# Sum over destinations in a graph network kernel: columns visited in pairs, one comparison for both one-hots

## The chip, the cores and the metric

The kernel runs on one core of a Trainium2 chip. The metric is the device time of one execution in microseconds (us); a time quoted for a kernel is the median of several executions. Five engines work side by side and meet through semaphores: PE (TensorE, matrix products), DVE (VectorE), ACT (ScalarE), POOL (GpSimd, here mostly issuing indirect DMAs) and SP (SyncE, issuing plain DMAs).

## What is computed

A stack of four graph layers over 1250 nodes with 768 features and 20000 edges, sorted by destination. The stage that the change touches is the second half of the relational layer L1:

```python
agg  = segment_sum(x[src], edge_type * n + dst, N_REL * n)
cnt  = segment_sum(ones, edge_type * n + dst, N_REL * n)
mean = agg.reshape(N_REL, n, -1) / maximum(cnt, 1)[..., None]
h1   = einsum('rni,rio->no', mean, W_rel) + x @ W_root + b_rgcn
xw   = h1 @ W_gcn          # the next stage, "L1"
```

The kernel computes `x @ W_rel[r]` for the nodes that relation r needs, writes these rows to a table `messages` in device memory, and then, per edge, fetches its row, scales it by 1/count and adds it at the edge's destination. This last step is the "sum over destinations".

## The kernel before

**Tiles and columns.** Destinations are cut into NT = 10 tiles of 128 nodes. The 20000 sorted edges stand in 157 columns of 128. A tile visits the columns that hold an edge of it, so a column on a border is visited twice. Counted from the sorted destinations, the ten tiles need 51, 22, 17, 14, 13, 11, 11, 10, 9 and 8 columns, 166 in all. The loop goes by quads of 4 columns, so the tiles visit 52, 24, 20, 16, 16, 12, 12, 12, 12 and 8: 184. `ctl_quad` holds the running count of quads; `visits[t]` are its values in registers.

**Steps of one visit.**
- POOL (L796) issues an indirect DMA that fetches 128 rows of 768 floats from `messages` into one of LAND = 8 slots of `y_ring` (part of `land`). It runs in rounds of 16 visits, so 12 rounds, 192 fetches; a fetch into a slot waits on `ylow` until the visit 8 earlier is done with the slot. Once in 8 fetches it copies 8 indices (L781).
- SP (L595) waits for each landing and passes it on as `yready`. After the last of the 192 it goes on to load the weights of the next stage into `w_raw`, which is the same memory as the slots.
- ACT (L1045) writes the weighted row, rounded to the matmul format, as the high part into `xw` (8 slots), and signals `yhigh`. It waits until PE is done with that slot (`ymm`).
- DVE makes the one-hot matrix edge to destination (L1531, 128x128, into `visit_hot`, 4 slots, waiting on `ymm` for PE's product 4 visits earlier), then the low part, weighted row less high part, in two halves of 384 (L1534), and signals `ylow`.
- PE waits on `ylow` and makes 4 matmuls (L1787): the one-hot against the high and the low part, in two halves of 384 columns each, added up in PSUM. It signals `ymm`.

**Around the visits of a tile.** PE first makes the root product of the tile (36 matmuls, L1577, from `h_t`), then transposes the next tile (6, L1568), then takes the visits. DVE takes the visits of tile t, then makes the low part of the next tile's transposes (`turn_low`, 3 operations of L1081), waits until PE is through with tile t and adds the bias (L1541), and only then starts on the visits of tile t+1. The order on each engine is the order of the code; each engine has one in-order queue.

Of the kernel before, what the change touches and what calls it, by code (L numbers as in the profile page):

```python
# [5 lines left out]
P = 128  # L6
# [14 lines left out]
QUAD = 4  # L21
DUO = 2
LAND = 8
RING = 4
# [150 lines left out]
def gnn_stack(nc, A, out):  # L175
# [42 lines left out]
    with ExitStack() as ctx:  # L218
# [26 lines left out]
        QMAX = NT * (ECP // QUAD)  # L245
        edge_words = 3 * ECP
# [9 lines left out]
        ctl_quad = sb("ctl_quad", [1, NT + 1], I32)  # L256
        ctl_col = sb("ctl_col", [1, NT], I32)
# [19 lines left out]
        visit_hot = agg_w[:, 0, 0:QUAD, :]  # L277
# [132 lines left out]
        def column(c0, q, q0, k, last=ECP - 1):  # L410

            return nc.s_assert_within(c0 + q * QUAD + k - q0 * QUAD, 0, last,
                                      skip_runtime_bounds_check_because="a tile's quads end within the padded columns")
# [8 lines left out]
        def landed(q, k):  # L422

            return y_ring[:, ds(q % 2 * QUAD + k, 1), :].rearrange("p a d -> p (a d)")

        def part(a, q, k):

            return y_part[:, a, ds(q % 2 * QUAD + k, 1), :].rearrange("p a d -> p (a d)")

        def visit_bounds(eng):  # L430

            return [eng.value_load(ctl_quad[0:1, t:t + 1], min_val=0, max_val=QMAX) for t in range(NT + 1)]

# [193 lines left out]
        def _(pool):  # L627
# [158 lines left out]
            with pool.Fori(0, rounds) as i:  # L786
                for u in range(2):
                    pool.wait_ge(Q.staged, i * 2 + (u + 1))
                    pool.sem_inc(turn_taken, 1)
                    for b in range(LAND):  # L790
                        pool.wait_ge(Q.ylow, i * (2 * LAND) + (u * LAND + b + 1))
# [10 lines left out]
        def _(act):  # L802
# [257 lines left out]
        def _(dve):  # L1060
# [270 lines left out]
            def one_hots(t, q0, q1, c0):  # L1331
                with dve.Fori(q0, q1) as q:
# [106 lines left out]
            def count_rounds():  # L1439

                link(dve.tensor_scalar(mv[0:1, 0:1], ctl_quad[0:1, NT:NT + 1], float(2 * LAND // QUAD - 1), None, ALU.add))
                link(dve.tensor_copy(ctl_half[0:1, 1:2], mv[0:1, 0:1]))
                link(dve.tensor_scalar(ctl_half[0:1, 1:2], ctl_half[0:1, 1:2], 2, None, ALU.arith_shift_right))
# [71 lines left out]
            for t in range(NT):  # L1515
                at = nc.s_assert_within(visits[t] * QUAD, 0, VMAX - ECP, skip_runtime_bounds_check_because="the list has room for all tiles")
# [4 lines left out]
            dve.sem_inc(Q.ylow, LAND)  # L1521
# [296 lines left out]
```

## Time and profile before

| what | us |
|---|---|
| median of 3 executions | 2637.85 (2626.13 to 2646.14) |
| the profiled execution: device time | 2617.63 |
| the profiled execution: span from first to last instruction | 2615.8 |
| of it, the sum over destinations: from the first low part to the last bias addition's start | 1564.7 to 1842.4, so 277.7 |
| busy in the whole span: PE / DVE / ACT / POOL | 2306.6 / 1519.9 / 1068.4 / 943.2 |

The span is one execution; the times of the other executions lie up to 1.1% above it. The table says that PE is the busiest engine over the whole program. The stage in question takes a tenth of the span, and there the engines stand in another relation, which the rows below show.

### The profile page before, as it was taken

The page shows a single profiled execution, that of the slowest core. Times are in us where ns is not written, and L with a number is a line of the kernel's source. Part 1 is how long each engine was busy: PE and PEld are TensorE (multiplying, and loading weights), DVE is VectorE, ACT ScalarE, POOL GpSimd, SP SyncE. Part 2 cuts the span into 40 slices and gives each one's busy share as a digit, 9 for nine tenths or more (in the row PEclk, how much of TensorE's full clock was granted, in tenths as well). Part 3 has the DMA queues.
Part 4 walks back from the last instruction along what each step waited for, and adds up shares of the span by engine and source line. Part 5 has one row for each costly group of instructions (what it writes and reads, how often), then busy time and mean ns, then how long its engine had stood idle before and what let it go on. Part 6 is the DMA issues. An engine that isn't in the chain of part 4 may idle for free.

```text
span 2615.8 us, 50347 instructions
## 1 busy us (share of the span) xinstructions
PE 2306.6 (88%) x12981; PEld 2156.6 (82%) x13015; DVE 1519.9 (58%) x2783; ACT 1068.4 (41%) x1833; POOL 943.2 (36%) x1124
## 2 busy tenths in 40 slices
PE   3677899869999999999999987888698979979899
PEld 1355689869999999999999985677697979978899
DVE  6665577654434344444433439988446776678534
ACT  4212422323444344444433436666232455357421
POOL 4766200025555555565555548776100000000000
PEclk9999999989999999999999999999899989989899
DMA  6000105345655565665665558877302010011103
GB/s 211 21 0 0 45 18 219 138 151 187 204 193 179 196 203 189 200 199 188 193 193 192 181 194 275 273 256 250 132 30 91 11 43 0 12 61 60 49 12 107
DMA packets 122475, 350.50 MB, mean 134 GB/s; under 512 B 30519, under 2 KB 31499, under 8 KB 122357
## 3 DMA queue, kind: packets, MB, share of 16 engines
q1 hardware_dynamic: 79973, 219.37, 24.1%
q0 software_dynamic: 42448, 130.46, 16.4%
q8 instruction: 27, 0.44, 0.1%
q14 instruction: 27, 0.22, 0.0%
HBM read 261.33 MB, written 92.26 MB: 135 GB/s over the span
## 4 chain that ended last, share of the span: by engine, by line
PE 59%; DMA 13%; DVE 10%; issue 8%; ACT 4%; DVEq 2%; SPq 2%; POOL 1%; ACTq 1%; POOLq 0%
PE ps L1577 36%; PE ps L1646 13%; DMA messages<-land 6%; DMA land<-in_L_gnn_W_rel 4%; PE ps L1712 4%; PE ps L1568 4%; DMA land<-messages,stage 1%; PE ps L1787 1%; DVE xw L1534 1%; DVE h_act L1162 1%; DVE w_a L1075 1%; DVE land L1175 1%; DVE land L1228 1%; SPq L556 1%; DVEq L1534 1%
## 5 line engine op out<-in xcount | busy, mean ns | idle before, releaser
L1577 PE MATMUL ps<-w_a,h_t 128*128 128x384 f32 x4968 | 924.7, 343 | 9.7 <-DVE h_t L1081 6.7
L1577 PEld LDWEIGHTS ps<-w_a,h_t 128*128 128x128 f32 x4968 | 878.4, 190 | 15.8 <-issue 6.1
L1646 PE MATMUL ps<-xw,agg_w 128*128 128x384 f32 x2500 | 461.5, 345 | 36.2 <-DVE agg_w L1184 30.6
L1646 PEld LDWEIGHTS ps<-xw,agg_w 128*128 128x128 f32 x2500 | 449.6, 194 | 44.6 <-issue 39.2
L1479 DVE TENSOR_TENSOR h_t<-ps,h_t 128x256 fp32r<-128x256 f32 x408 | 172.2, 422 | 532.1 <-ACT h_t L1008 529.3
L1577 PE MATMUL ps<-xw,h_t 128*128 128x384 f32 x2448 | 444.6, 339 | 0.1
L1577 PEld LDWEIGHTS ps<-xw,h_t 128*128 128x128 f32 x2448 | 421.9, 188 | 0.4 <-issue 0.4
L1008 ACT ACTIVATE h_t<-ps 128x256 fp32r<-128x256 f32 x408 | 156.6, 384 | 533.9 <-PE ps L1577 412.0
L701 POOL DMA_INDIRECT stage<-slot_table,stage x171 | 179.3, 1049 | 223.2 <-DMA stage<-inv_table,stage 181.2
L796 POOL DMA_INDIRECT land<-messages,stage x192 | 204.5, 1065 | 78.7 <-issue 48.0
L1568 PE MATMUL ps<-ident,land 128*128 128x128 f32 x1122 | 160.1, 281 | 74.5 <-DVE land L1088 40.7
L1534 DVE SCALAR_TENSOR_TENSOR xw<-land,table,xw x368 | 209.7, 610 | 12.8 <-ACT xw L1045 10.2
L1045 ACT ACTIVATE xw<-land,table x184 | 171.4, 937 | 104.4 <-SPq L595 78.4
L1787 PE MATMUL ps<-xw,agg_w 128*128 x736 | 172.0, 363 | 45.0 <-DVE xw L1534 44.9
L1568 PEld LDWEIGHTS ps<-ident,land 128*128 128x128 f32 x1122 | 136.2, 145 | 87.1 <-issue 24.0
L690 POOL DMA_INDIRECT h_act<-h_table,stage x139 | 144.1, 1037 | 156.3 <-DMA h_table<-h_act 82.1
L701 POOL DMA_INDIRECT stage<-inv_table,stage x171 | 178.2, 1042 | 59.0 <-issue 55.6
L1787 PEld LDWEIGHTS ps<-xw,agg_w 128*128 128x128 f32 x736 | 123.2, 191 | 91.2 <-issue 91.0
L666 POOL DMA_INDIRECT marks<-ones,stage x157 | 165.4, 1054 | 77.7 <-POOL stage L657 37.0
L817 ACT ACTIVATE h_t<-ps 128x256 fp32r<-128x256 f32 x153 | 58.6, 384 | 246.8 <-PE ps L1577 174.4
L1712 PE MATMUL ps<-land 128*128 128x512 bf16 (+1 forms) x519 | 113.5, 358 | 43.8 <-DVE land L1343 41.7
L1081 DVE TENSOR_TENSOR h_t<-ps,h_t 128x256 fp32r<-128x256 f32 x183 | 73.2, 419 | 122.7 <-ACT h_t L817 122.3
(217 smaller groups left out, 2226.4 us busy)
## 6 DMA issues: line engine op xcount, KB each, us to landing
land<-in_L_gnn_W_rel SPq DMA_DIRECT2D x198, 384.0 KB
messages<-land SPq DMA_DIRECT2D x136, 384.0 KB
land<-x_state SPq DMA_DIRECT2D x40, 384.0 KB, 3.0
messages<-land SPq DMA_DIRECT2D x9, 1536.0 KB, 16.9
land<-in_L_gnn_W SPq DMA_DIRECT2D x10, 1152.0 KB
x_state<-land SPq DMA_DIRECT2D x30, 384.0 KB, 2.3
adj<-x_state SPq DMA_DIRECT2D x10, 384.0 KB, 3.0
h_act<-x_state SPq DMA_DIRECT2D x1, 3840.0 KB, 15.5
```

Source lines behind the costliest of these rows:

```text
L666: pool.indirect_dma_start(out=marks[k], out_offset=bass.IndirectOffsetOnAxis(stage[:, 4 * u + k:4 * u + k + 1], 0), in_=ones[:, 0:1], in_o ...
L701: pool.indirect_dma_start(out=found[:, a, m:m + 1], out_offset=None, in_=tab, in_offset=bass.IndirectOffsetOnAxis(key_at[:, a, m:m + 1], 0))\
L796: pool.indirect_dma_start(out=y_ring[:, b, :], out_offset=None, in_=messages, in_offset=bass.IndirectOffsetOnAxis(stage[:, u * LAND + b:u ...
L1008: act.activation(h_t[:, 0, 2 * g:2 * g + 2, :], turn_group(g).rearrange("p (k n) -> p k n", k=2), ACT.Copy)\
L1045: act.activation(part(0, q, k), landed(q, k), ACT.Copy, scale=edge_weight[:, ds(j, 1)]).then_inc(Q.yhigh, 1)
L1479: dve.tensor_tensor(h_t[:, 1, 2 * g:2 * g + 2, :], turn_group(g).rearrange("p (k n) -> p k n", k=2), h_t[:, 0, 2 * g:2 * g + 2, :].bitcast ...
L1534: ins = dve.scalar_tensor_tensor(part(1, q, k)[:, h * HF:(h + 1) * HF], landed(q, k)[:, h * HF:(h + 1) * HF], edge_weight[:, ds(j, 1)], pa ...
L1568: ins = pe.transpose(turn_out(k), tile[:, k * P:(k + 1) * P], ident[:])
L1577: ins = pe.matmul(acc(h), h_t[:, a, k, :], w[:, b, k, h * HF:(h + 1) * HF], start=(k == 0 and a == 0 and b == 0), stop=(stop and k == KB - ...
L1646: ins = pe.matmul(ps[:, 2 + 2 * u + h, 0:wide], at, xw[:, c, b, h * HF:h * HF + wide], start=first, stop=last, skip_group_check=True)
L1712: ins = pe.matmul(ps_flat[:, lo:hi], oh[:, k, 0:P], oh[:, k, P + lo:P + hi], start=False, stop=True, skip_group_check=True)
L1787: ins = pe.matmul(acc[h], visit_hot[:, k, :], part(b, q, k)[:, h * HF:(h + 1) * HF], start=False, stop=True, skip_group_check=True)
```

## The change

Visits go by pairs. `ctl_pair` (running count of pairs) is computed in the counting stage by seven small DVE operations, `count_pairs`, between the one-hots of tile 0 and the reciprocal of the first layer norm. The ten tiles then visit 52, 22, 18, 14, 14, 12, 12, 10, 10 and 8 columns: 86 pairs, 172 visits. The rounds of POOL and SP become 11, 176 fetches. DVE makes the two low parts of a pair first and then both one-hots in one operation of 128x2x128; `visit_hot` has two slots, so this operation waits until PE is through with the whole pair before. `ylow` counts three steps per pair (VISITED = 12 per 8 visits), and PE waits once per pair, for the third, and then makes 8 matmuls. POOL's fetch into a slot waits for that visit's low part, as before.

```diff
@@ POOL
-                        pool.wait_ge(Q.ylow, i * (2 * LAND) + (u * LAND + b + 1))
+                        pool.wait_ge(Q.ylow, i * (2 * VISITED) + (u * VISITED + b // DUO * (DUO + 1) + b % DUO + 1))
@@ ACT
-                    for k in range(QUAD):
-                        j = column(first_col[t], q, visits[t], k)
-                        act.wait_ge(Q.yready, q * QUAD + (k + 1))
-                        act.wait_ge(Q.ymm, q * QUAD + (k + 1))
+                    for k in range(DUO):
+                        j = column(first_col[t], q, visits[t], k, group=DUO)
+                        act.wait_ge(Q.yready, q * DUO + (k + 1))
+                        act.wait_ge(Q.ymm, q * DUO + (k + 1))
@@ DVE, counting stage
+            def count_pairs():
+
+                c_p, c_all, c_int = small[0:1, 4, 16:16 + NT], small[0:1, 5, 16:16 + NT], smalli[0:1, 1, 0:NT]
+                link(dve.tensor_scalar(c_p, c_n, float(DUO - QUAD), None, ALU.add))
+                link(dve.tensor_copy(c_int, c_p))
+                link(dve.tensor_scalar(c_int, c_int, 1, None, ALU.arith_shift_right))
+                link(dve.tensor_copy(c_p, c_int))
+                link(dve.tensor_tensor_scan(c_all, c_p, c_p, 0.0, ALU.add, ALU.max))
+                dve.memset(ctl_pair[0:1, 0:1], 0)
+                link(dve.tensor_copy(ctl_pair[0:1, 1:NT + 1], c_all))
             one_hots(0, *quads(dve, 0))
+            count_pairs()
@@ DVE, sum over destinations
-                    for k in range(QUAD):
-                        j = column(first_col[t], q, visits[t], k)
-                        dve.wait_ge(Q.ymm, q * QUAD + (k + 1 + QUAD))
-                        dve.tensor_scalar(visit_hot[:, k, :], iota_n[:, t * P:(t + 1) * P], edge[:, 0, ds(j, 1)], None, ALU.is_equal)
-                        dve.wait_ge(Q.yhigh, q * QUAD + (k + 1))
+                    for k in range(DUO):
+                        j = column(first_col[t], q, visits[t], k, group=DUO)
+                        dve.wait_ge(Q.yhigh, q * DUO + (k + 1))
                         for h in range(2):
                             ins = dve.scalar_tensor_tensor(part(1, q, k)[:, h * HF:(h + 1) * HF], landed(q, k)[:, h * HF:(h + 1) * HF],
                                                            edge_weight[:, ds(j, 1)], part(0, q, k)[:, h * HF:(h + 1) * HF].bitcast(F32),
                                                            ALU.mult, ALU.subtract)
                         ins.then_inc(Q.ylow, 1)
+                    j = column(first_col[t], q, visits[t], 0, ECP - DUO, group=DUO)
+                    dve.wait_ge(Q.ymm, q * DUO + LAND)
+                    dve.tensor_tensor(visit_hot, iota_n[:, t * P:(t + 1) * P].unsqueeze(1).broadcast_to([P, DUO, P]),
+                                      edge[:, 0, ds(j, DUO)].unsqueeze(2).broadcast_to([P, DUO, P]), ALU.is_equal).then_inc(Q.ylow, 1)
@@ PE
-                    for k in range(QUAD):
-                        pe.wait_ge(Q.ylow, q * QUAD + (k + 1 + LAND))
+                    pe.wait_ge(Q.ylow, q * (DUO + 1) + (DUO + 1 + VISITED))
+                    for k in range(DUO):
```

On DVE, at the start of the visits of the second tile, this stood in the queue (the rows of two of a quad's four visits; `agg_w` is the memory of `visit_hot`, `xw` that of the parts, ISA rows carry waits and addresses):

```order
L1531 ISA [waits sum_ymm]
L1531 TENSOR_SCALAR agg_w<-iota_n,table 128x128
L1532 REGISTER_ALU
L1534 ISA [waits sum_yhigh]
L1534 ISA x2
L1534 SCALAR_TENSOR_TENSOR xw<-land,table,xw 128x384
L1534 ISA x2
L1534 SCALAR_TENSOR_TENSOR xw<-land,table,xw 128x384
L1530 REGISTER_ALU
L1531 ISA [waits sum_ymm]
L1531 TENSOR_SCALAR agg_w<-iota_n,table 128x128
```

and this stands there now, from the second low part of a pair to the first of the next tile's:

```order
L1547 SCALAR_TENSOR_TENSOR xw<-land,table,xw 128x384
L1547 ISA x2
L1547 SCALAR_TENSOR_TENSOR xw<-land,table,xw 128x384
L1552 REGISTER_ALU
L1553 ISA [waits sum_ymm]
L1553 TENSOR_TENSOR agg_w<-iota_n,table 128x256
L1542 REGISTER_ALU
L1542 COMPARE_AND_BRANCH
L1084 TENSOR_TENSOR h_t<-ps,h_t 128x256 [waits sum_high] x3
L1557 REGISTER_ALU
L1558 TENSOR_TENSOR h_act<-ps,land 128x768 [waits sum_ymm]
```

The wait on PE's products stood ahead of every visit's low part; it now stands behind both low parts of a pair, with the loop's branch right behind the operation that waits.

On PE, behind the transposes of the next tile, one visit was this:

```order
L1787 ISA [waits sum_ylow]
L1787 MATMUL ps<-xw,agg_w 128x384
L1787 ISA
L1787 MATMUL ps<-xw,agg_w 128x384
L1787 ISA
L1787 MATMUL ps<-xw,agg_w 128x384
L1787 ISA
L1787 MATMUL ps<-xw,agg_w 128x384
L1784 REGISTER_ALU
L1787 ISA [waits sum_ylow]
```

and the second half of a pair with the end of the loop is this now:

```order
L1804 MATMUL ps<-xw,agg_w 128x384
L1804 ISA
L1804 MATMUL ps<-xw,agg_w 128x384
L1804 ISA
L1804 MATMUL ps<-xw,agg_w 128x384
L1804 ISA
L1804 MATMUL ps<-xw,agg_w 128x384
L1799 REGISTER_ALU
L1799 COMPARE_AND_BRANCH
```

A wait stood ahead of each four matmuls; one stands ahead of eight.

## Rows read from the trace of the kernel before

**Rows 1.** Busy time, first tile's visits: us; each engine's busy us (instructions); granted clock; DMA.
```profile
1564.00:1637.00 73.00, 53.31 (x217) 36.77 (x216) 67.85 (x158) 49.88 (x57) 58.22 (x58) 0.95 0.86 279
```
**Rows 2.** Waits from 1564 to 1843 us: total us, times, longest.
```profile
PE ps L1787 <- DVE xw L1534: 44.9, 135, 1.4
POOL land L796 <- DVE xw L1534: 22.1, 13, 2.2
...
DVE agg_w L1531 <- PE ps L1787: 16.0, 9, 1.9
```
**Rows 3.** Timeline over the visits of the fourth tile (16 visits): start, us, engine, line.
```profile
1700.06 1.07 DVE L1081 TENSOR_TENSOR h_t<-ps,h_t 128x256 fp32r<-128x256 f32 x3
...
1700.29 0.98 PE L1787 MATMUL ps<-xw,agg_w 128*128 x4 [0.30 <-DVE xw L1534]
...
1701.31 0.96 DVE L1541 TENSOR_TENSOR h_act<-ps,land 128x768 f32<-128x768 f32 x1 [0.18 <-PE ps L1787]
...
1702.18 0.28 DVE L1531 TENSOR_SCALAR agg_w<-iota_n,table 128x128 fp32r<-128x128 uint16 x1
...
1702.38 1.14 DVE L1534 SCALAR_TENSOR_TENSOR xw<-land,table,xw  x2
...
1703.43 0.42 DVE L1531 TENSOR_SCALAR agg_w<-iota_n,table 128x128 fp32r<-128x128 uint16 x1
...
1708.03 3.95 PE L1787 MATMUL ps<-xw,agg_w 128*128 x20
...
1709.15 0.33 DVE L1531 TENSOR_SCALAR agg_w<-iota_n,table 128x128 fp32r<-128x128 uint16 x1 [1.87 <-PE ps L1787]
...
1709.67 1.15 DVE L1534 SCALAR_TENSOR_TENSOR xw<-land,table,xw  x2 [0.19 <-issue]
...
1724.60 1.07 DVE L1081 TENSOR_TENSOR h_t<-ps,h_t 128x256 fp32r<-128x256 f32 x3
```
**Rows 4.** The chain that ended last, same place: start, us; DVEq is DVE's sequencer.
```profile
1708.28 2.82 PE ps L1787 x16
...
1717.43 0.06 DVEq L1527
...
1717.73 0.08 DVEq L1531
```
**Rows 5.** Groups of DVE comparisons of two tensors in the counting stage: busy, mean ns.
```profile
L1341 DVE TENSOR_TENSOR land<-iota_n,table 128x512 bf16 x33 | 22.7, 689 | 11.1 <-PE ps L1712 11.1
...
L1343 DVE TENSOR_TENSOR land<-iota_n,table 128x136 bf16<-128x136 uint16 x46 | 13.6, 295 | 0.0
```
**Rows 6.** Timeline, first tile's visits: first low part, slow stretch, two fetches, last end.
```profile
1564.66 1.15 DVE L1534 SCALAR_TENSOR_TENSOR xw<-land,table,xw  x2 [6.68 <-ACT xw L1045]
...
1612.13 6.66 PE L1787 MATMUL ps<-xw,agg_w 128*128 x20 [0.72 <-DVE xw L1534]
...
1632.69 0.95 POOL L796 DMA_INDIRECT land<-messages,stage  x1 [0.30 <-issue]
...
1634.28 1.17 POOL L796 DMA_INDIRECT land<-messages,stage  x1 [0.16 <-POOL stage L781]
...
1635.77 1.08 DVE L1081 TENSOR_TENSOR h_t<-ps,h_t 128x256 fp32r<-128x256 f32 x3
```
**Rows 7.** Timeline from the last tile's start to the next stage's weight load.
```profile
1827.32 1.07 DVE L1081 TENSOR_TENSOR h_t<-ps,h_t 128x256 fp32r<-128x256 f32 x3
...
1842.37 0.96 DVE L1541 TENSOR_TENSOR h_act<-ps,land 128x768 f32<-128x768 f32 x1 [1.16 <-PE ps L1787]
1842.48 0.96 POOL L796 DMA_INDIRECT land<-messages,stage  x1 [0.16 <-issue]
1848.25 0.93 SPq L448 DMA_DIRECT2D land<-in_L_gnn_W_gcn  x2
```
**Rows 8.** Timeline of the counting stage, where the new small operations come in.
```profile
85.15 0.17 DVE L1351 TENSOR_TENSOR seg_max<-att,seg_max 128x10 f32<-128x10 f32 x1
...
87.80 1.01 ACT L943 ACTIVATE h_act<-h_act,seg_max 128x768 f32<-128x768 f32 x1
```

More of the change, by code:

```diff
@@ L23 @@
 LAND = 8
+VISITED = LAND // DUO * (DUO + 1)
 RING = 4
@@ L245, in gnn_stack @@
         QMAX = NT * (ECP // QUAD)
+        DMAX = NT * (ECP // DUO)
         edge_words = 3 * ECP
@@ L256, in gnn_stack @@
         ctl_quad = sb("ctl_quad", [1, NT + 1], I32)
+        ctl_pair = sb("ctl_pair", [1, NT + 1], I32)
         ctl_col = sb("ctl_col", [1, NT], I32)
@@ L276, in gnn_stack @@
         y_part = xw[:, :, 0:LAND, 0:D]
-        visit_hot = agg_w[:, 0, 0:QUAD, :]
+        visit_hot = agg_w[:, 0, 0:DUO, :]
         h_flat = h_act[:].rearrange("p t d -> p (t d)")
@@ L408, in quads, with column @@
             return q0, q1, eng.value_load(ctl_col[0:1, ds(t, 1)], min_val=0, max_val=EC - 1)
-        def column(c0, q, q0, k, last=ECP - 1):
-            return nc.s_assert_within(c0 + q * QUAD + k - q0 * QUAD, 0, last,
+        def column(c0, q, q0, k, last=ECP - 1, group=QUAD):
+            return nc.s_assert_within(c0 + q * group + k - q0 * group, 0, last,
                                       skip_runtime_bounds_check_because="a tile's quads end within the padded columns")
@@ L422, in landed @@
         def landed(q, k):
-            return y_ring[:, ds(q % 2 * QUAD + k, 1), :].rearrange("p a d -> p (a d)")
+            return y_ring[:, ds(q % (LAND // DUO) * DUO + k, 1), :].rearrange("p a d -> p (a d)")
         def part(a, q, k):
-            return y_part[:, a, ds(q % 2 * QUAD + k, 1), :].rearrange("p a d -> p (a d)")
+            return y_part[:, a, ds(q % (LAND // DUO) * DUO + k, 1), :].rearrange("p a d -> p (a d)")
         def visit_bounds(eng):
-            return [eng.value_load(ctl_quad[0:1, t:t + 1], min_val=0, max_val=QMAX) for t in range(NT + 1)]
+            return [eng.value_load(ctl_pair[0:1, t:t + 1], min_val=0, max_val=DMAX) for t in range(NT + 1)]
         def first_columns(eng):
@@ L1439, in count_rounds @@
             def count_rounds():
-                link(dve.tensor_scalar(mv[0:1, 0:1], ctl_quad[0:1, NT:NT + 1], float(2 * LAND // QUAD - 1), None, ALU.add))
+                link(dve.tensor_scalar(mv[0:1, 0:1], ctl_pair[0:1, NT:NT + 1], float(2 * LAND // DUO - 1), None, ALU.add))
                 link(dve.tensor_copy(ctl_half[0:1, 1:2], mv[0:1, 0:1]))
-                link(dve.tensor_scalar(ctl_half[0:1, 1:2], ctl_half[0:1, 1:2], 2, None, ALU.arith_shift_right))
+                link(dve.tensor_scalar(ctl_half[0:1, 1:2], ctl_half[0:1, 1:2], 3, None, ALU.arith_shift_right))
             def agg_first():
@@ L1515, in _ @@
             for t in range(NT):
-                at = nc.s_assert_within(visits[t] * QUAD, 0, VMAX - ECP, skip_runtime_bounds_check_because="the list has room for all tiles")
+                at = nc.s_assert_within(visits[t] * DUO, 0, VMAX - ECP, skip_runtime_bounds_check_because="the list has room for all tiles")
                 if t > 0:
@@ L1520, in _ @@
             dve.sem_inc(Q.ofree, 2)
-            dve.sem_inc(Q.ylow, LAND)
+            dve.sem_inc(Q.ylow, VISITED)
             turn_low(Q, 0)
@@ L1537, in _ @@
                         ins.then_inc(Q.ylow, 1)
+                    j = column(first_col[t], q, visits[t], 0, ECP - DUO, group=DUO)
+                    dve.wait_ge(Q.ymm, q * DUO + LAND)
+                    dve.tensor_tensor(visit_hot, iota_n[:, t * P:(t + 1) * P].unsqueeze(1).broadcast_to([P, DUO, P]),
+                                      edge[:, 0, ds(j, DUO)].unsqueeze(2).broadcast_to([P, DUO, P]), ALU.is_equal).then_inc(Q.ylow, 1)
                 if t < NT - 1:
                     turn_low(Q, t + 1)
-                dve.wait_ge(Q.ymm, visits[t + 1] * QUAD + LAND)
+                dve.wait_ge(Q.ymm, visits[t + 1] * DUO + LAND)
                 dve.tensor_tensor(halves(h_act[:, t, :]), ps[:, t % 2 * 2 + 2:t % 2 * 2 + 4, 0:HF], halves(bias), ALU.add)\
                    .then_inc(Q.ofree, 1)
-            dve.sem_inc(Q.ylow, 2 * LAND)
+            dve.sem_inc(Q.ylow, 2 * VISITED)
             dve.wait_ge(Q.ofree, NT + 2)
```

## The prediction

> **What bounds the kernel now.** The page's busy shares name PE (88% of the span), but they are an average over stages, and the change is in one of them. So the first view to read is the list of waits in the stretch of the sum over destinations. In 279 us PE waited 44.9 us for DVE's low parts, in 135 pieces; DVE waited 16.0 us for PE, in only 9 pieces, one for each border between two tiles [rows 2]. Between the borders, then, DVE sets the pace, and at each border PE does.
>
> The timeline of one tile says how. DVE's one-hot starts 0.20 us before the next low part (1702.18 to 1702.38) and the two low halves take 1.05 us (1702.38 to 1703.43), so a visit takes 1.25 us of DVE with nothing between [rows 3]. A whole tile of 16 visits takes 24.54 us, from one start of the next tile's low parts to the next (1700.06 to 1724.60). In it there is a fixed part: the fifth visit's low part starts at 1709.67, 9.61 us after the tile's start; its 1.06 us and eleven more visits of 1.256 us end at 1724.55, as seen. So a tile of n visits takes 4.39 + 1.256 n [rows 3]. The fixed part is the root product: PE is busy with it and the transposes until 1708.03, DVE gets four visits ahead (four one-hot slots) and then stands still for 1.87 us until the first visit is multiplied [rows 3].
>
> POOL is close behind. A fetch takes 0.95 us and 0.30 us to the next, and once in eight fetches the step is 1.59 us (1632.69 to 1634.28) [rows 6]. That makes (7 x 1.25 + 1.59)/8 = 1.29 us per visit: above DVE's 1.256, but without the fixed part of a tile. In the first tile, with 52 visits, it is POOL's pace that counts: 52 x 1.29 = 67.1 us, and 71.1 us were taken (1564.66 to 1635.77) [rows 6]. In the other tiles POOL has room and waits for DVE's low parts, 22.1 us in 13 pieces [rows 2].
>
> After the last visit there is a tail. The last fetch, which no visit uses, is issued at 1842.48, 0.11 us after the last bias addition begins, and SP starts the next weights only at 1848.25, once it has landed [rows 7]. PE has nothing to do there, so this is on the path.
>
> All times below are measured against the profiled execution (2617.63 us, 20 us under the median of 2637.85); the difference found is then put on the median.
>
> **Fewer visits and fetches: a gain.** 184 visits become 172, 192 fetches 176. What 12 visits are worth is in the tile sums below.
>
> **The one-hots: nearly nothing.** Two slots of 0.20 us go [rows 3]. What comes is one comparison of 256 elements. Comparisons of two tensors took 295 ns with 136 elements and 689 ns with 512 [rows 5], so 1.05 ns per element and 421 ns for 256; a slot is 0.08 us shorter than the recorded time (0.28 against 0.20 [rows 3]), so 0.34 us. A pair is then 2.12 + 0.34 = 2.46 us of DVE against 2.51 for two visits.
>
> **The new wait: a loss on every pair.** The one-hot operation waits for all of the pair before. Behind it on DVE's queue stand the branch and the next pair's low parts. PE's side: a matmul of a run takes 2.82/16 = 0.177 us [rows 4]; four of them end 0.98 us after they start, so the last adds 0.45 [rows 3], and eight take 7 x 0.177 + 0.45 = 1.69. From the end of DVE's operation to PE's start 0.16 us (estimate: the low parts end 0.08 us after 1700.06, when their slot ends, and PE starts at 1700.29), from PE's end to DVE's one-hot 0.15 us (1708.03 + 0.97 to 1709.15) [rows 3]. The loop over both engines is 0.42 + 0.16 + 1.69 + 0.15 = 2.42 us, just under DVE's 2.46. So the wait ends only as the low parts end, and the sequencer can't run ahead. How long it then needs is seen behind the one stalled one-hot: 0.52 us from its start to the low part's (1709.15 to 1709.67), where 0.20 is usual [rows 3]. The branch now stands in this piece; it takes DVE's sequencer 0.30 us (1717.43 to 1717.73) [rows 4] where the step between two visits took about 0.09 us, so 0.73 us. Two pairs follow from each other thus: low parts 2.12, then the stretch from a one-hot over PE to the next release 2.42, then 0.73: 5.27 us, or **2.63 us for a pair**. The bounds: 2.46 if the wait is always over in time, 2.78 if the branch's 0.30 us is lost twice in two pairs. I take 2.63, since the rows give each of its parts.
>
> **The border of two tiles: a loss.** Times from the start of the next tile's low parts. PE starts the root product when eight matmuls are in, not four: 4 x 0.177 = 0.71 us later. Before, the first visit's matmuls started at 7.97 and the stalled one-hot at 9.09; now they start at 8.68 and end four matmuls later, so the second pair's one-hot starts at 9.09 + 0.71 + 0.71 = 10.51. DVE meanwhile does the first pair and the second pair's low parts, so it still reads four landed rows ahead and the fetches are not held longer for it. Third pair's low parts: 10.51 + 0.73 = 11.24. With P pairs a tile takes 11.24 + 2.46 + 2.63 (P - 3) = 13.70 + 2.63 (P - 3). The eight middle tiles have 56 pairs: 8 x 13.70 + 2.63 x 32 = 193.8 us. Before, with 124 visits: 8 x 4.39 + 1.256 x 124 = 190.9. **+2.9 us**; with 2.46 -2.6, with 2.78 +7.7.
>
> **The last tile.** Eight visits both times. Before, 15.05 us from 1827.32 to the addition at 1842.37 [rows 7]. Now 13.70 + 2.63 = 16.33, less 0.63 for the transposes that this tile doesn't have (before, DVE was through 1.16 us ahead of 1842.37, less 0.08, so after 13.81 us, where the formula gives 14.44), plus the eight matmuls until the addition, 0.08 + 0.16 + 1.69 + 0.04 = 1.97 (0.04 from 1701.27 to 1701.31 [rows 3]): 17.67. **+2.6 us** (2.2 to 3.0).
>
> **The first tile.** 26 pairs of 2.63 are 68.4 us, and POOL's pace 67.1 is no longer the larger one. Before, late rows and a stretch at the lower clock brought 71.1. The lower clock, 1.2 GHz, is in a run of 20 matmuls of 6.66 us, 0.333 us each [rows 6]; the stretch's mean was 0.95 [rows 1]. With four one-hot slots this hardly showed; now a pair in it takes about 1 us more, 3 pairs. 68.4 + 3 + a piece of the late rows is 73: **+1.9 us** (-3 if DVE stays within POOL's pace, +6 if every late row comes on top).
>
> **The tail: a gain.** 176 fetches for 172 visits: the last waits for the low part 8 visits earlier, the fourth of the last tile, not for the last visit, and is issued while PE is at the root product of the last tile; it lands long before the end. SP then waits for the addition only: 0.96 us and some 0.4 us. Instead of 5.88 us from the addition's start to the weights (1842.37 to 1848.25) [rows 7] it is 1.4. **-4.5 us** (-4.9 to -4.0).
>
> **The counting stage: nothing.** Seven operations of about 0.2 us (the reciprocal's neighbour took 0.17 [rows 8]), 1.4 us, come ahead of the layer norm's last step. That was done at 85.32, and ACT took it up at 87.80, being busy until then [rows 8]: 2.5 us of cover. Without it the loss would be 1.4.
>
> **The sum.** +2.9 + 2.6 + 1.9 - 4.5 = +2.9 us: 2620.5 for a profiled execution like the one shown, 2640.8 for the median. The terms' bounds reach from -8 to +13.
>
> **What speaks against larger operations.** DVE is not full over the whole stretch: it waits 1.87 us at a border while PE works, and PE waits 44.9 us for it in small pieces [rows 2, 3]. PE now gets eight matmuls at once where it got four, and the forecast prices that with 0.71 us twice at each border and half a hand-over in each pair. The Trainium skill, Perfetto Trace Analysis, Optimizing Scalar/DVE Operations, says that where DVE isn't saturated and causes bubbles on other engines, breaking instructions up may let work complete sooner; the change does the reverse. Taken strictly it would give the time of rival 2, 2660 instead of 2641.
>
> **The rivals.** (1) *Visits alone count.* The new waits stay hidden in every tile, and a visit fewer is worth 1.256 us: -12 x 1.256 - 4.5 = -19.6, 2618.3. For it: DVE's slots are without gaps between borders [rows 3]. Against: the 2.42 us of the loop leave only 0.04. (2) *The hand-over is lost in every pair.* The wait for PE and the refilling of DVE's queue do not overlap, in each pair and not in each second one: 2.46 + 0.73 - 0.34 = 2.85 us; 86 x 0.22 = +19, 2660. (3) *Fetches set the whole stage.* 16 fetches fewer at 1.29 us and the tail: -25, 2613. Against it: POOL waits for DVE in the later tiles [rows 2]. (4) *The lower clock.* PE idles about 0.9 us ahead of each burst where it idled 0.30 [rows 3]; the one slow stretch followed idle time, 0.72 us ahead of the slow run itself [rows 6]. At 1.2 GHz the loop is 0.42 + 0.16 + 7 x 0.333 + 0.5 + 0.15 = 3.56, 0.93 more for each pair, and nothing hides it. If it holds over the first tile that is 26 x 0.93 = +24: 2665; over half of all pairs +40, 2681. It decides, as slower by over 1%, from 25 pairs on. Against it: 1.00 was granted over nearly the whole stage with similar work per us. That the change doesn't do what it says is ruled out by the order of the instructions.
>
> **How the numbers follow.** Forecast 0.54, own range 2632 to 2650. Rival 1: 0.16. Rival 2: 0.13. Rival 3: 0.05. Rival 4: 0.12. The range leaves out rivals 3 and 4: 2617 to 2662. One per cent, 26 us, is about what a measurement of this kernel can tell from no change. Faster by over 1% (under 2611.5): part of rival 3, 0.03. Slower by over 1% (over 2664): rival 4 and a little of rival 2, 0.12. Within: 0.85.
>
> **What the changed profile would show.** Low parts and one-hots in the pattern 4 + 1 with 2.6 us from pair to pair; a small gap behind the one-hot operation, marked as issue; at borders DVE standing about 3 us for PE instead of 1.87; the comparison at 0.42 us; the weights' DMA within 1.5 us of the last addition's start; the granted clock near 1.00. A pair of 2.5 us speaks for rival 1, 2.85 for rival 2, a clock near 0.5 over many pairs for rival 4. The prediction is wrong if a pair isn't 2.5 to 2.8 us, or if the tail stays.

## The result, and the profile after

The changed kernel takes 2645.8 us in the median of 20 executions, the kernel before 2631.74 on the same chips (20 executions): 14.1 us slower in the medians. The ratio over all executions is 1.0059, interval 1.0039 to 1.008, which is 15.5 us (10 to 21). The forecast was 2640.8, within 1%, slightly slower.

The head of the page of the changed kernel shows its span and busy times:

```profile
span 2643.9 us, 49865 instructions
...
PE 2284.3 (86%) x12933; PEld 2153.7 (81%) x12967; DVE 1500.0 (57%) x2668; ACT 1056.4 (40%) x1821; POOL 937.2 (35%) x1106
```

PE, DVE and POOL are all less busy than before (2306.6, 1519.9, 943.2 us), and the kernel is slower: work left, waits came. The span itself can't be compared: in the profiled executions the first low part stands anywhere from 1564.7 to 1598.1 us, over code that is the same but for the few small operations in the counting stage. So all readings below are of the stage, from the first low part to the last bias addition's start, and of the tail, from there to the next weights' DMA:

| us | stage | first tile | eight middle tiles | last tile | tail |
|---|---|---|---|---|---|
| before | 277.7 | 71.1 | 191.5 | 15.0 | 5.9 |
| after | 294.2 | 76.7 | 199.6 | 17.9 | 1.0 |

Stage and tail make +16.4 - 4.9 = +11.5 us of the measured 15.5, inside its interval; from the weights' DMA to the end both take the same (767.6 and 768.3). With stage, tail and end taken off the medians, 1580.5 us are left for the code ahead of the stage before and 1582.3 after, so hardly anything of the loss lies there.

Waits of the changed kernel from 1580 to 1875 us, as in [rows 2]:

```profile
PE ps L1804 <- DVE agg_w L1553: 86.0, 77, 2.0
ACT xw L1048 <- SPq L598: 64.5, 78, 2.7
POOL land L799 <- DVE xw L1547: 53.5, 59, 3.5
ACT xw L1048 <- PE ps L1804: 47.2, 39, 3.4
DVE agg_w L1553 <- PE ps L1804: 27.6, 12, 3.0
POOL land L799 <- issue: 22.0, 66, 1.8
DVE xw L1547 <- ACT xw L1048: 18.0, 18, 8.2
DVE xw L1547 <- issue: 12.0, 29, 0.7
```

PE waits for DVE 86.0 us where it waited 44.9; POOL waits for low parts 53.5 us in 59 pieces, against 22.1 in 13. POOL has room now: fetches no longer set the pace. And DVE's low parts have a wait that named no engine, 12.0 us as "issue" in 29 pieces, against 1.9 us of it before. That is for the most part the gap behind the one-hot operation. The name in such a row is not a safe guide. By the ends of ACT's operations, at 33 of the 46 gaps ahead of a visit's low part (17.3 us) the high part had been ready for over 1 us, also where the row names ACT; at the other 13 (4.5 us) it had ended less than 0.75 us before. The timeline of DVE and PE inside a tile shows the gap:

```profile
1673.24 0.42 DVE L1553 TENSOR_TENSOR agg_w<-iota_n,table 128x256 fp32r<-128x256 uint16 x1
...
1673.85 1.67 PE L1804 MATMUL ps<-xw,agg_w 128*128 x8 [0.79 <-DVE agg_w L1553]
...
1674.18 2.20 DVE L1547 SCALAR_TENSOR_TENSOR xw<-land,table,xw  x4 [0.52 <-issue]
...
1676.30 0.42 DVE L1553 TENSOR_TENSOR agg_w<-iota_n,table 128x256 fp32r<-128x256 uint16 x1
...
1676.64 2.20 DVE L1547 SCALAR_TENSOR_TENSOR xw<-land,table,xw  x4
...
1676.91 1.66 PE L1804 MATMUL ps<-xw,agg_w 128*128 x8 [1.39 <-DVE agg_w L1553]
...
1678.76 0.42 DVE L1553 TENSOR_TENSOR agg_w<-iota_n,table 128x256 fp32r<-128x256 uint16 x1
...
1679.68 2.29 DVE L1547 SCALAR_TENSOR_TENSOR xw<-land,table,xw  x4 [0.51 <-issue]
```

From a one-hot to the low part behind it: 0.94 us (1673.24 to 1674.18), then 0.34 (1676.30 to 1676.64), then 0.92. Pairs take 3.06 and 2.46 us in turn, 2.76 in the mean. No piece says "waits for PE" here, since PE's eight matmuls end each time before DVE is through with its low parts. What differs is how long before: ahead of the one-hot of 1676.30 they end at 1675.52, 0.78 us earlier, and the queue behind the wait is ready in time; ahead of that of 1678.76 they end at 1678.57, 0.19 us earlier, and it is not.

### The profile page after: what moved, and what is told of

The parts are those of the page before. It is cut to its first block, busy times and chain, and to the rows that moved or that the text cites. A ratio compares the mean times of both kernels' runs of the same rounds, so it can differ in the third digit from the quotient of the medians.

```text
span 2643.9 us, 49865 instructions
## 1 busy us (share of the span) xinstructions
PE 2284.3 (86%) x12933; PEld 2153.7 (81%) x12967; DVE 1500.0 (57%) x2668; ACT 1056.4 (40%) x1821; POOL 937.2 (35%) x1106
## 4 chain that ended last, share of the span: by engine, by line
PE 42%; DMA 26%; DVE 10%; issue 9%; SPq 5%; ACT 4%; DVEq 3%; ACTq 1%; POOL 0%; POOLq 0%
PE ps L1594 20%; DMA messages<-land 15%; PE ps L1663 12%; DMA land<-in_L_gnn_W_rel 9%; PE ps L1729 4%; PE ps L1804 3%; PE ps L1585 2%; SPq L559 1%; DMA land<-messages,stage 1%; SPq L573 1%; DVE xw L1547 1%; DVEq L1547 1%; DVE h_act L1165 1%; DVE agg_w L1553 1%; DVE w_a L1078 1%
## 5 line engine op out<-in xcount | busy, mean ns | idle before, releaser
L1663 PEld LDWEIGHTS ps<-xw,agg_w 128*128 128x128 f32 x2500 | 447.3, 193 | 45.0 <-issue 39.3
L799 POOL DMA_INDIRECT land<-messages,stage x176 | 200.7, 1140 | 92.9 <-DVE xw L1547 53.5
L1804 PE MATMUL ps<-xw,agg_w 128*128 x688 | 147.2, 356 | 86.0 <-DVE agg_w L1553 86.0
L1048 ACT ACTIVATE xw<-land,table x172 | 159.9, 937 | 130.3 <-SPq L598 76.7
L1804 PEld LDWEIGHTS ps<-xw,agg_w 128*128 128x128 f32 x688 | 119.3, 192 | 111.3 <-issue 111.3
L1547 DVE SCALAR_TENSOR_TENSOR xw<-land,table,xw x344 | 190.4, 614 | 30.0 <-ACT xw L1048 18.0
```

The lines of the kernel that those rows point to most:

```text
L799: pool.indirect_dma_start(out=y_ring[:, b, :], out_offset=None, in_=messages, in_offset=bass.IndirectOffsetOnAxis(stage[:, u * LAND + b:u ...
L1048: act.activation(part(0, q, k), landed(q, k), ACT.Copy, scale=edge_weight[:, ds(j, 1)]).then_inc(Q.yhigh, 1)
L1547: ins = dve.scalar_tensor_tensor(part(1, q, k)[:, h * HF:(h + 1) * HF], landed(q, k)[:, h * HF:(h + 1) * HF], edge_weight[:, ds(j, 1)], pa ...
L1663: ins = pe.matmul(ps[:, 2 + 2 * u + h, 0:wide], at, xw[:, c, b, h * HF:h * HF + wide], start=first, stop=last, skip_group_check=True)
L1804: ins = pe.matmul(acc[h], visit_hot[:, k, :], part(b, q, k)[:, h * HF:(h + 1) * HF], start=False, stop=True, skip_group_check=True)
```

## The experiments

Every experiment's stage, tail and fetches, read as above (one profiled execution each). Slots are those of the one-hots; fetch is the mean duration of POOL's indirect DMA issue in the stage's stretch of the trace; ratios are to the kernel before, with interval.

| kernel | visits | slots | order on DVE | stage | fetch | ratio |
|---|---|---|---|---|---|---|
| before | 184 | 4 | hot, low | 277.7 | 1.07 | 1 |
| after | 172 | 2 | lows, merged hot | 294.2 | 1.15 | 1.0059 (1.0039 to 1.008) |
| e3 | 184 | 2 | lows, merged hot | 308.2 | 1.15 | 1.0105 (1.007 to 1.0139) |
| e1 | 184 | 4 | lows, merged hot | 284.1 | 1.17 | 1.0045 (1.0014 to 1.0077) |
| e4 | 184 | 4 | merged hot, lows | 296.9 | 1.24 | 1.0067 (1.0032 to 1.0102) |
| e2 | 172 | 2 | hot, low | 313.2 | 1.09 | 1.0109 (1.0071 to 1.0148) |
| e9 | 184 | 4 | hot on two tensors, low | 276.0 | 1.04 | 1.0011 (0.9978 to 1.0045) |
| e7 | 172 | 2 | lows, two hots | 296.0 | 1.11 | 1.0035 (0.9999 to 1.0071) |
| e6 | 184 | 4 | lows, two hots | 283.3 | 1.15 | 1.0011 (0.9976 to 1.0046) |
| e8 | 172 | 4 | hot, low | 264.8 | 1.06 | 0.993 (0.9892 to 0.9967) |
| e10 | 172 | 4 | two hots, lows | 281.6 | 1.22 | 1.0003 (0.9974 to 1.0033) |
| e11 | 172 | 4 | lows, two hots | 278.0 | 1.20 | 0.9977 (0.9946 to 1.0007) |
| e12 | 172 | 4 | lows, merged hot | 266.9 | 1.20 | 0.995 (0.9917 to 0.9983) |

**e3: the order alone.** Each tile keeps its old number of visits; order, merging and slots are the changed ones.

```diff
-                link(dve.tensor_scalar(c_p, c_n, float(DUO - QUAD), None, ALU.add))
-                ...
+                link(dve.tensor_scalar(c_p, c_q, float(QUAD // DUO), None, ALU.mult))
```

> The changed order with the padding of before: the pair counts are twice the quad counts, so 184 visits and 192 fetches again; low parts first, one merged operation, two one-hot slots. Theory A (the hand-over behind the merged operation and the border cost the time, the fewer visits gave some back): middle tiles 8 x 13.9 + 2.76 x 38 = 216 us against 191.6, first tile 77, last 18, tail as before; the stage from the first low part to the last addition takes about 310 us against 277.7 of before and 294.2 of the change, so +33 us, ratio to before 1.0125. Theory B (the 16 fewer visits and fetches matter little, the loss lies outside the stage): the time of the change, ratio 1.006.

Measured: 2665.38 us, stage 308.2. The order with its two slots costs 30 us of stage (310 were expected); the 12 visits fewer of the changed kernel give 14 of them back (308.2 to 294.2; the sum of the prediction has 15). A gain and a loss, not one small effect.

**e1: four slots.** The same with two buffers of one-hots, each for a pair, so the merged operation waits for the pair before the last; two pairs stand in one loop body.

```diff
-        visit_hot = agg_w[:, 0, 0:DUO, :]
+        visit_hot = agg_w[:, 0, 0:2 * DUO, :]
-                with dve.Fori(visits[t], visits[t + 1]) as q:
+                with dve.Fori(visits[t], visits[t + 1], 2) as q:
+                    for p in range(2):
-                    dve.wait_ge(Q.ymm, q * DUO + LAND)
+                        dve.wait_ge(Q.ymm, (q + p) * DUO + (LAND - DUO))
```

> As the order alone (184 visits, low parts first, merged one-hots behind them), but two pairs stand in one loop body and each has its own two one-hot slots, so the merged operation waits for the pair before the last, not for the last. Theory A (what costs is the wait for the pair just ahead): every pair takes 2.46 us, no gap behind the merged operation, middle tiles 185 us; the stage takes about 270 us, ratio to before 0.997. Theory B (what costs is the order, low parts first with eight matmuls in one burst, whatever the slots): about 300 us or more, ratio above 1.006.

Measured: 2656.54 us, stage 284.1, where 270 or 300 were expected. 24 us came back with the slots, the middle tiles being near the old 191.5 (193.8), but the stage is 6 us over before's, not under it. Something in the order costs besides. e1 also holds the price of the hand-over in parts, since only every second pair has the loop's branch behind it. Eight times in e1 a one-hot was held up by PE, each time one without the branch behind it. Two of the eight in DVE's timeline:

```profile
1701.88 0.42 DVE L1551 TENSOR_TENSOR agg_w<-iota_n,table 128x256 fp32r<-128x256 uint16 x1 [0.49 <-PE ps L1803]
1702.57 2.21 DVE L1545 SCALAR_TENSOR_TENSOR xw<-land,table,xw  x4 [0.27 <-issue]
...
1733.03 0.43 DVE L1551 TENSOR_TENSOR agg_w<-iota_n,table 128x256 fp32r<-128x256 uint16 x1 [0.48 <-PE ps L1803]
1733.72 2.21 DVE L1545 SCALAR_TENSOR_TENSOR xw<-land,table,xw  x4 [0.26 <-issue]
```

The low part follows 0.69 us after the one-hot, in all eight, with the high part ready for 2 us or more. That is the hand-over without the branch; in the changed kernel it is 0.97 behind a one-hot held up by PE (10 of 12), with the branch in it. Most other gaps of e1 are no measure of it: there the high part had ended only 0.5 or 0.6 us before.

**e4: merged one-hot first**, four slots, and PE signalled at each low part, as before the change.

```diff
+                        dve.wait_ge(Q.ymm, (q + p) * DUO + (LAND - DUO))
+                        dve.tensor_tensor(visit_hot[:, p * DUO:(p + 1) * DUO, :], ...)
                         for k in range(DUO):
                             ... low part of k, then_inc(Q.ylow, 1)
-                    pe.wait_ge(Q.ylow, q * (DUO + 1) + (DUO + 1 + VISITED))
+                            pe.wait_ge(Q.ylow, (q + p) * DUO + (k + 1 + VISITED))
```

> 184 visits, two pairs in a body, four one-hot slots; the merged operation stands ahead of the pair's low parts, and each visit signals and is multiplied on its own, four matmuls at a time. Theory A: 2.46 us for a pair and nearly the border of before, stage about 278 us, ratio 1.000. Theory B (merging the two comparisons is itself dear): stage above 285 us.

Measured: 2654.5 us, stage 296.9. A miss by some 19 us. Here the fetches on POOL were longest, 1.24 us in the mean. Its timeline on DVE behind a border:

```profile
1751.44 0.42 DVE L1543 TENSOR_TENSOR agg_w<-iota_n,table 128x256 fp32r<-128x256 uint16 x1 [2.94 <-PE ps L1803]
1751.96 2.21 DVE L1549 SCALAR_TENSOR_TENSOR xw<-land,table,xw  x4
```

The merged one-hot was held up and takes 0.42 us as in e1, and yet the low part follows after 0.52 us, as behind a small one-hot in the old order. So it is not the length of the operation that makes 0.69 us in e1.

**e2: pairs and two slots in the old order.**

```diff
                     for k in range(DUO):
+                        dve.wait_ge(Q.ymm, q * DUO + (k + 1 + LAND - DUO))
+                        dve.tensor_scalar(visit_hot[:, k, :], ...)
                         ... low part of k
```

> Pairs with 172 visits and 176 fetches as in the change, but the order of before, one comparison ahead of each visit's low part and a signal for each visit, with two one-hot slots as in the change. Theory A (the number of slots is what holds DVE): DVE is only two visits ahead of PE, the loop one-hot, low part, PE and back takes 2.63 us for two visits, 1.31 for one, and the border lets DVE do two visits instead of four; middle tiles about 200 us, stage about 290, less 4.9 of tail, ratio about 1.003. Theory B (order and merging cost, slots don't): 12 visits fewer at 1.256 us and the tail, -20 us, ratio 0.9925.

Measured: 2661.42 us, stage 313.2, far over what was expected. The timeline of DVE in it:

```profile
1690.37 0.28 DVE L1546 TENSOR_SCALAR agg_w<-iota_n,table 128x128 fp32r<-128x128 uint16 x1
1690.56 1.14 DVE L1549 SCALAR_TENSOR_TENSOR xw<-land,table,xw  x2
...
1691.78 0.28 DVE L1546 TENSOR_SCALAR agg_w<-iota_n,table 128x128 fp32r<-128x128 uint16 x1
...
1692.30 1.15 DVE L1549 SCALAR_TENSOR_TENSOR xw<-land,table,xw  x2 [0.24 <-issue]
1693.37 0.48 DVE L1546 TENSOR_SCALAR agg_w<-iota_n,table 128x128 fp32r<-128x128 uint16 x1
```

Two visits take 3.00 us (1690.37 to 1693.37) where 2.51 is usual: every second one-hot has the 0.52 us behind it that [rows 3] show behind a stalled one. So two slots are as dear in the old order; what the loss hangs on is the buffer, and the new order softens it.

After these four a theory C stood for what was left in e1 and e4: the merged operation reads two tensors, and that lengthens POOL's fetches.

**e9: two inputs, nothing else.** The kernel before, its one-hot written as a comparison of two tensors.

```diff
-                        dve.tensor_scalar(visit_hot[:, k, :], iota_n[...], edge[:, 0, ds(j, 1)], None, ALU.is_equal)
+                        dve.tensor_tensor(visit_hot[:, k, :], iota_n[...], edge[:, 0, ds(j, 1)].broadcast_to([P, P]), ALU.is_equal)
```

> The kernel of before with one edit: each 128x128 one-hot is made by an operation on two tensors (the destination number broadcast along the row) instead of a comparison of one tensor with a scalar. DVE's own time hardly changes (0.29 us against 0.28). Theory C (an operation with two tensor inputs leaves POOL no gap to write its fetches in, between low parts that have two tensor inputs as well): POOL's fetch goes from a median of 0.957 us to about 1.09 us and a mean of 1.15 to 1.23, and the stage from 277.7 us to 288 to 297, ratio 1.004 to 1.007. Without theory C: median 0.96, stage 277 to 280, ratio 1.000.

Measured: 2637.33 us, stage 276.0, fetches as before (1.04 us in the mean, 0.955 in the median). Theory C fell.

**e7 and e6: the change, and e1, without the merging.**

```diff
-                    dve.tensor_tensor(visit_hot, ... [P, DUO, P], ALU.is_equal).then_inc(Q.ylow, 1)
+                    for k in range(DUO):
+                        ins = dve.tensor_scalar(visit_hot[:, k, :], iota_n[...], edge[:, 0, ds(j, 1)], None, ALU.is_equal)
+                    ins.then_inc(Q.ylow, 1)
```

> The change with its merged operation taken apart: two comparisons with a scalar, still behind both low parts and in two slots, one signal for both. The hand-over between DVE and PE stays, DVE's share of it is 0.06 us longer. Theory C: POOL's fetch falls from a median of 1.09 us (mean 1.14) to 0.96 to 0.98, fewer rows come late, the stage is 290 to 297 us against 294.2. Theory A alone: the fetch stays at 1.09, the stage is 297 to 300 us.

> 184 visits, low parts first, two pairs in a body with two one-hot slots each, as the run with two buffers (stage 284.1 us, POOL's fetch median 1.09), but with two comparisons with a scalar instead of the merged operation. Theory C: the fetch's median is 0.96 to 0.98 and the stage 273 to 278 us. If what holds that run back is not the merged operation's two inputs: median 1.09 and stage 284 to 288.

Measured: e7 2646.84 us, stage 296.0 (changed kernel 294.2); e6 2636.92 us, stage 283.3 (e1 284.1). Merging by itself moves nothing that these comparisons can tell. The fetches were long in both (1.11 and 1.15 us in the mean) without any merged operation.

**e8: pairs with four slots in the old order.** Only the number of visits and fetches is the changed one. Since a tile may have an odd number of pairs, the second pair of a loop body stands under a condition.

```diff
-                with dve.Fori(visits[t], visits[t + 1]) as q:
+                with dve.Fori(visits[t], visits[t + 1], 2) as q:
+                    ... pair q: wait as of four slots, hot, low, hot, low; slots 0 and 1
+                    with dve.If(q + 1 < visits[t + 1]):
+                        ... pair q + 1; slots 2 and 3
```

> What the part on fewer visits is worth alone, with nothing else of the change: 172 visits and 176 fetches, order of before (one comparison with a scalar ahead of each low part, a signal for each visit), four one-hot slots; a body holds two pairs, the second under a condition. Theory: 12 visits x 1.256 us = 15 us off the stage, 262.6 us, and the tail falls from 5.9 to 1.0 us: -20 us, ratio 0.9925. If the conditional branches on DVE or PE show: up to 0.3 us for 46 bodies, 276 us, ratio 0.997.

Measured: 2612.22 us against 2632.01, ratio 0.993; stage 264.8, 12.9 under before, tail 0.99. This beats both kernels.

**e10, e11, e12: the new orders on e8.** They part what e1, e4 and e6 had mixed with the old number of visits. Against e8, e10 takes both one-hots first and then both low parts; e11 takes the low parts first and two one-hots behind them, PE signalled once a pair; e12 is e11 with the merged one-hot, so the changed kernel with four slots.

```diff
                     for k in range(DUO):
-                        dve.wait_ge(Q.ymm, ...)
-                        dve.tensor_scalar(visit_hot[:, k, :], ...)
+                        ... (e10: a loop of its own for these two, ahead of the low parts)
                         ... low part of k
+                    ... (e11: two tensor_scalar; e12: one tensor_tensor over both slots)
```

> The kernel of pairs, four slots and the order of before (stage 264.8 us, POOL's fetches 0.956 us in the median), with one edit: both one-hots of a pair come first, each a comparison with a scalar, then both low parts back to back; PE is still signalled visit by visit. Theory G (four low halves back to back on DVE are what lengthens POOL's fetches): fetches of 1.05 us or more in the median, a stage of about 269 us, ratio to the kernel before 0.995. Rival S (the lengthening comes with the release of PE by pairs, not with the grouping): fetches of 0.96 us, a stage of 265 us, ratio 0.993.

> Pairs, four slots, low parts first and both one-hots behind them in two comparisons with a scalar; PE is signalled once a pair. The kernel with quads and this order took 283.3 us for 184 visits; 12 visits fewer at 1.256 us make 268 us. Theory G and rival S both: fetches of 1.05 us in the median; stage 268 us, ratio to the kernel before about 0.994. If the hand-over were lost with four slots too, it would be 290 us.

> The changed kernel with one edit alone: four one-hot slots in place of two, so that the merged one-hot operation waits for the pair before the last. The order, the merging and the count of pairs stay. Theory A (the two-slot wait is what the change loses by): the stage falls from 294.2 us to 284.1 less 12 visits at 1.256 us, 269 us, ratio to the kernel before about 0.994. Rival (the order or the merged operation costs as much by itself): 285 us or more, ratio 1.002.

Measured: e10 2629.61 us, stage 281.6; e11 2626.36, stage 278.0, 10 us over what was expected; e12 2617.46, stage 266.9, before being at 2632.49.

e12 against the changed kernel is one edit (for the four slots two pairs stand in a loop body, the second under a condition, so a branch still follows each one-hot), and it is worth 27 us of stage (294.2 to 266.9): theory A holds, and the ratio turns from 1.0059 to 0.995. 23 of the 27 us are in the eight middle tiles (199.6 to 176.4), 1.6 in the first. Its timeline in a tile:

```profile
1774.57 0.42 DVE L1566 TENSOR_TENSOR agg_w<-iota_n,table 128x256 fp32r<-128x256 uint16 x1
...
1774.90 2.20 DVE L1547 SCALAR_TENSOR_TENSOR xw<-land,table,xw  x4
...
1777.02 0.42 DVE L1553 TENSOR_TENSOR agg_w<-iota_n,table 128x256 fp32r<-128x256 uint16 x1
...
1777.36 2.26 DVE L1560 SCALAR_TENSOR_TENSOR xw<-land,table,xw  x4
...
1779.53 0.42 DVE L1566 TENSOR_TENSOR agg_w<-iota_n,table 128x256 fp32r<-128x256 uint16 x1
```

From a one-hot to the low part 0.33 and 0.34 us, each time: in this stretch the 0.9 is gone. Where PE still holds a one-hot up, as behind a border, 0.85 us are left (1771.59 to 1772.44).

e10 against e8 is one edit too, and there rival S lost: PE is signalled visit by visit, and still the fetches are longer. POOL's groups in the stage, first of e8:

```profile
L799 POOL DMA_INDIRECT land<-messages,stage x172 | 181.5, 1055 | 70.7 <-issue 41.2 <-DVE xw L1549 24.0 <-POOL stage L784 3.3
```

and of e10:

```profile
L799 POOL DMA_INDIRECT land<-messages,stage x170 | 207.6, 1221 | 60.2 <-issue 38.7 <-DVE xw L1551 15.3 <-POOL stage L784 3.4
```

POOL is 26 us busier with the same fetches, and waits for low parts 15.3 us where it was 24.0. The stage is 16.8 us longer. The median fetch is 1.05 us, as theory G had it; the stage went further than expected (269 us), and so did the ratio (0.995). The timeline of e10:

```profile
1798.47 2.20 DVE L1551 SCALAR_TENSOR_TENSOR xw<-land,table,xw  x4
1799.36 2.21 POOL L799 DMA_INDIRECT land<-messages,stage  x1 [0.30 <-issue]
...
1800.98 2.20 DVE L1564 SCALAR_TENSOR_TENSOR xw<-land,table,xw  x4
1801.57 1.66 POOL L784 CAST stage<-land 128x8 int32 x1
```

A fetch that began inside four low halves in a row took 2.21 us, to 1801.57, which is 0.90 after their end (1800.67); the copy of eight indices, 0.20 us long at 1777.90 in e8, took 1.66 us and ended 0.05 after the low halves (1803.23 and 1803.18). What lengthens POOL's work is thus the grouping of the low halves. How DVE holds POOL back is not shown by these runs.

But e12's fetches are as long as e11's and e10's (1.20, 1.20, 1.22 us), and its stage is 11 and 15 us shorter. Where DVE's time goes between the first low part and the last addition shows why. A gap ahead of a low part is put down to a late high part where ACT's operation had ended less than 0.75 us before, and to the start of the queue otherwise; what is missing from a sum are gaps under 0.15 us:

| us | stage | busy | waits for PE | starts of the queue | late high parts |
|---|---|---|---|---|---|
| before | 277.7 | 252.9 | 18.7 | 1.3 | 4.1 |
| after | 294.2 | 234.5 | 37.9 | 17.3 | 4.5 |
| e8 | 264.8 | 238.8 | 21.1 | 1.6 | 2.8 |
| e10 | 281.6 | 240.5 | 24.6 | 1.6 | 13.2 |
| e11 | 278.0 | 239.7 | 16.8 | 4.4 | 16.5 |
| e12 | 266.9 | 235.1 | 14.5 | 3.9 | 11.6 |

All three kernels with four slots and grouped low halves lose 9 to 14 us against e8 to late high parts. e12 has that loss as well, and gets most of it back elsewhere: 7 us fewer of waiting for PE at the borders and 4 us less of work. The four slots took from the changed kernel 23 us of waits for PE and 13 us of starts of the queue; 7 us of late high parts came up in their place. That the late high parts follow from the longer fetches fits all rows, but no run has changed the fetches alone. Why e11 has 5 us more of them than e12 can't be said with one profile of each.

The whole loss in stage and tail is then a sum of three steps: -17.8 us for the fewer visits (e8), +2.1 for the order and the merging with four slots (e12), +27.3 for two slots instead of four, together the +11.5 of the profiles but for rounding.

## Why the prediction was right, and where not

The likeliest case came about, by the mechanism that the prediction gave; its size was off: +11.5 us in the profile for a forecast of +2.9. That 2645.8 us lie in the forecast's own range of 2632 to 2650 is partly luck. The range was set around the 2637.85 us of three executions; around the 2631.74 of twenty it would be 2626 to 2644. The difference of the medians, +14.1, lies between the forecast's +2.9 and the +22 of rival 2, nearer to the latter. The wider range, 2617 to 2662, holds it either way.

- **The new wait.** The pattern of two kinds of pairs is as worked out, and so are the comparison (0.42 us recorded, 421 ns forecast) and eight matmuls (1.67 us; 1.69). The failing step is "the branch ... takes DVE's sequencer 0.30 us ... where the step between two visits took about 0.09 us, so 0.73 us". From the one-hot to the next low part it is 0.90 to 0.98 us, 0.94 as a rule inside a tile and 0.97 where PE held the one-hot up: 0.2 more. e1 parts it. Without the branch it is 0.69, so the branch is worth 0.97 - 0.69 = 0.28 where I had 0.21. The other 0.17 (0.69 - 0.52) is what I left out. It is not the length of the merged operation, since e4 has 0.52 to 0.54 behind it (0.63 once). It lies in the register operations that DVE's sequencer does in between for the low part's addresses: 0.04, 0.16, 0.09 and 0.05 us behind a held-up one-hot before, 0.06, 0.15, 0.23 and 0.06 in e1, and the same 0.15, 0.23 and 0.07 behind the branch in the changed kernel. That they are longer because in the old order the one-hot's own address is worked out ahead of its wait is likely, but not shown. A long pair is then 2.12 + 0.94 = 3.06, and the mean (3.06 + 2.46)/2 = 2.76 in place of 2.63.
- **Borders.** The second pair's one-hot was forecast 10.51 us after the tile's start; it was 10.48 (1693.25 to 1703.73). The stall there is 2.98 us, "about 3" forecast. The third pair's low parts follow 0.97 us later, at 11.45 in place of 11.24. The row names ACT, but the high part had been ready for 7 us, so this too is the start of the queue. The rows:

```profile
1693.25 1.08 DVE L1084 TENSOR_TENSOR h_t<-ps,h_t 128x256 fp32r<-128x256 f32 x3
...
1703.73 0.43 DVE L1553 TENSOR_TENSOR agg_w<-iota_n,table 128x256 fp32r<-128x256 uint16 x1 [2.98 <-PE ps L1804]
1704.70 2.20 DVE L1547 SCALAR_TENSOR_TENSOR xw<-land,table,xw  x4 [0.54 <-ACT xw L1048]
```

- **The middle tiles.** With these two numbers alone the prediction's formula gives 8 x (11.45 + 2.46) + 32 x 2.76 = 199.6 us, and 199.6 were measured. So the whole miss of this term (+8.0 in place of +2.9) is the mis-sized hand-over.
- **The last tile.** +2.8, forecast +2.6.
- **The first tile.** +5.6, forecast +1.9. 26 pairs of 2.76 are 71.8 in place of 68.4, which is 3.4 of the 3.7. That sum fits, but it is not shown to be the cause: e12 hardly has this hand-over and still took 75.2 us for the first tile, 4.1 over before's. Two pairs at the lower clock were nearly as priced, 3.69 us each (forecast 3.56), in this stretch of DVE's timeline:

```profile
1586.05 0.42 DVE L1553 TENSOR_TENSOR agg_w<-iota_n,table 128x256 fp32r<-128x256 uint16 x1 [0.84 <-PE ps L1804]
...
1589.74 0.43 DVE L1553 TENSOR_TENSOR agg_w<-iota_n,table 128x256 fp32r<-128x256 uint16 x1 [0.49 <-PE ps L1804]
...
1593.43 0.43 DVE L1553 TENSOR_TENSOR agg_w<-iota_n,table 128x256 fp32r<-128x256 uint16 x1 [0.51 <-PE ps L1804]
```

- **The tail.** -4.9 us, at the end of its bounds (-4.5, -4.9 to -4.0). SP's DMA follows the addition at once, not 0.4 us later:

```profile
1874.65 0.96 DVE L1558 TENSOR_TENSOR h_act<-ps,land 128x768 f32<-128x768 f32 x1 [1.90 <-PE ps L1804]
1875.63 0.93 SPq L451 DMA_DIRECT2D land<-in_L_gnn_W_gcn  x2
```

- **The counting stage** cost nothing: ACT took up the layer norm's last step at 85.31, before the change at 87.80 [rows 8].
- **The rivals.** Rival 2's place was right and its price nearly met in the half of the pairs where it decides: 0.6 us in each second pair, 2.76 in the mean, nearer to its 2.85 than to the forecast's 2.63. Rival 1's time is that of another kernel: with four slots and the old order, fewer visits count alone; e8 took 19.8 us less in the medians (17.8 in stage and tail) for the 19.6 that rival 1 had. Rival 4 did not come: over the stretch behind the start the granted clock was 1.00. Windows of the changed kernel, the clock in the third column from the end:

```profile
1580.00:1590.00 10.00, 6.86 (x26) 5.57 (x24) 7.61 (x15) 7.47 (x9) 7.41 (x8) 0.68 0.88 280
1590.00:1600.00 10.00, 6.69 (x26) 5.55 (x27) 7.88 (x17) 6.12 (x7) 6.27 (x8) 0.80 0.72 215
1600.00:1875.00 275.00, 195.06 (x1020) 171.50 (x1018) 219.33 (x437) 152.10 (x183) 188.43 (x178) 1.00 0.73 228
```

- **The rule that breaking instructions up may help** where DVE isn't saturated but makes other engines wait (the Trainium skill, Perfetto Trace Analysis, Optimizing Scalar/DVE Operations) is not borne out for the merged comparison: taken apart it makes no difference that the runs can tell (e7, e6). Of PE's 86.0 us of waiting, 22 go with the shared buffer, since 63.9 are left in e12.
- **What the prediction didn't see**: the grouped low halves lengthen POOL's fetches (1.07 to 1.15 us in the changed kernel). Here it is hidden, since DVE's wait sets the pace and POOL waits 53.5 us for it: DVE loses 4.5 us to late high parts, before the change 4.1. Once the wait is gone it is 11.6 us (e12).

## What to carry to other kernels

A change that saves work and halves a buffer is two changes: price them apart, and try the saving with the old buffer first. Here the saving was worth 18 us, the buffer cost 27 (new order) to 48 (old order), for the most part where DVE stands waiting for PE at a border between tiles, and the version with the saving and all four slots is the one to keep. When a loop over two engines comes out within a few hundredths of a microsecond of the slower engine's own time, count the queue's start behind the wait as paid in every second round: all register operations that stand between the stalled operation and the next one, and the branch.

## What was unexpected of the hardware

- The queue's start behind a stalled operation depends on what stands between the two operations and not on how long the stalled one is: 0.52 to 0.54 us from start to start behind one-hots of 0.28 to 0.42 us (before, e2, e4), 0.69 with longer register operations in between (e1), 0.85 with a condition's branch too (e12), 0.97 with a loop's (the changed kernel). Where the queue runs ahead the branch costs nothing: 0.34 us.
- POOL's issue of an indirect DMA takes 1.04 to 1.09 us in the mean when a one-hot stands between two visits' low parts, 1.11 to 1.24 when four low halves stand in a row, single ones to 2.52 us (e6; before the change 2.08). It was neither the comparison's two inputs (e9) nor the merging (e6, e7) nor the signalling by pairs (e10).
